# Routing and experts of a mixture layer joined in one unrolled block, three expert steps in flight

### What is the reference?

```python
u = _ln_t(t)                                             # layer norm without weights
logits = jnp.einsum('bsd,ed->bse', u, gate_w) + gate_b
probs = jax.nn.softmax(logits, axis=1)                   # over the 1024 tokens of a batch
vals, idx = jax.lax.top_k(probs.transpose(0, 2, 1), 8)   # each expert takes 8 tokens
pooled = jnp.einsum('bked,bke->bed', gathered, topv)     # weighted sum of the 8: one row
h = gelu(concat(pooled, 1) @ weight1[e])                 # 128+1 -> 512
out = concat(h, 1) @ weight2[e]                          # 512+1 -> 128
outputs[b, idx] += out * topv                            # back to the chosen tokens
t = t + outputs
```

### What does the change do?

Both functions become one, `mixture`, in one block without loops. Routing runs in 24 steps: each step works on different stages of up to three groups of tiles, and the softmax, ranking, turning and gathering of a set are placed 6 to 11 steps behind its first group. ScalarE normalizes three of a group's four tiles, VectorE one. The gathered product has 128 columns instead of 64. The ring holds 20 experts. The bias rows are loaded and turned at the start. In the expert part a step holds the first product of quad n, the transpose of quad n-1 and the second product of quad n-2. Results stay in SBUF: eight DMAs a quad, issued by ScalarE, move rows from `y_quad` to `y`, and the bias is added ahead of them. The return product uses 128 rows and 256 columns a matmul, 32 matmuls in place of 64. The result is written over `u` and stored from there by two queues. Three larger clears on GpSimd (`b2`, `pooled`, `y`) stand between the first groups.

```diff
-RING = 16
+RING = 20
...
-def route(nc, d, k, ring):
-def experts(nc, d, k, ring):
+def mixture(nc, d, k):
+    STEPS = GROUPS + 8
...
+        def at_step(n, lag):
+
+            s, rest_of = divmod(n - lag, 4)
+            return s if rest_of == 0 and 0 <= s < SETS else None
...
         @block.sync
...
+            sp.dma_start(b1_rows[:].rearrange("e p j -> e (p j)"), w1_d[:, C, :]).then_inc(b_loaded, 16)
+            for e in range(RING):
+                load_w1(sp, d, ring, e, e)
+                load_w2(sp, d, ring, e, e)
...
+            for q in range(TURN, QUADS):
+                sp.wait_ge(h_made, q - TURN + 1)
+                for r in range(QUAD):
+                    load_w1(sp, d, ring, QUAD * q + r, QUAD * (q % TURN) + r)
+                sp.wait_ge(y_made, q - TURN + 1)
+                for r in range(QUAD):
+                    load_w2(sp, d, ring, QUAD * q + r, QUAD * (q % TURN) + r)
+            for s in range(SETS):
+                for half in range(2):
+                    sp.wait_ge(summed, 4 * s + 2 * half + 2)
+                    sp.dma_start(out_tiles[4 * s + half], u[:, 16 * s + 4 * half:16 * s + 4 * half + 4, :]).then_inc(stored[0], 16)
...
         @block.tensor
...
+            def turn_u(g):
+                pe.wait_ge(unit_first, g + 1)
+                pe.wait_ge(unit_others, g + 1)
...
+                        last = nc.tensor.matmul(ps_d[:, 0, at:at + P], u[:, (2 * s + b) * TILES + i, :], turned_c[:, i // 4, i % 4, :],
+                                                start=(i == 0), stop=(i == TILES - 1))
...
+            for n in range(STEPS):
+                if 0 <= n - 2 < GROUPS:
+                    gate(n - 2)
+                s = at_step(n, 9)
+                if s is not None:
+                    turn_chosen(s)
+                if 0 <= n - 1 < GROUPS:
+                    turn_u(n - 1)
+                s = at_step(n, 10)
+                if s is not None:
+                    gather(s)
+
+            def hidden(q):
+                place, p = q % 2, QUAD * (q % TURN)
+                if q == 0:
+                    pe.wait_ge(pool_copied, SETS)
+                if q >= 2:
+                    pe.wait_ge(h_copied, q - 1)
+                for r in range(QUAD):
+                    pe.wait_ge(ring["w1_loaded"][p + r], 16 * (q // TURN) + 16)
+                    last = nc.tensor.matmul(ps_a[PAD * r:PAD * r + PAD, place, :], pooled[:, QUAD * q + r, :], w1[:, p + r, :], start=True, stop=True)
+                last.then_inc(h_made, 1)
+
+            def back(q):
+                place, p = q % 2, QUAD * (q % TURN)
+                pe.wait_ge(h_done, q + 1)
+                if q >= 2:
+                    pe.wait_ge(y_biased, q - 1)
+                for r in range(QUAD):
+                    pe.wait_ge(ring["w2_loaded"][p + r], 16 * (q // TURN) + 16)
+                    for j in range(H1):
+                        last = nc.tensor.matmul(ps_c[PAD * r:PAD * r + PAD, place, 0:C], h[:, place, j, r, :], w2[:, p + r, j, :], start=(j == 0), stop=(j == H1 - 1))
+                last.then_inc(y_made, 1)
+
+            def turn_h(q):
+                pe.wait_ge(h_copied, q + 1)
+                if q >= 2:
+                    pe.wait_ge(h_biased, q - 1)
+                for j in range(H1):
+                    last = transpose(nc, ps_b[:, q % 2, j * P:(j + 1) * P], h_raw[:, q % 2, j::H1], k["ident"][:])
+                last.then_inc(h_turned, 1)
+            for n in range(QUADS + 2):
+                if n < QUADS:
+                    hidden(n)
+                if 1 <= n <= QUADS:
+                    turn_h(n - 1)
+                if n >= 2:
+                    back(n - 2)
+            for i in range(2):
+                pe.wait_ge(y_moved[i], 16 * 2 * QUAD * (QUADS // 2))
+            spare = (ps_d, ps_a)
+            for v in range(4 * SETS):
+                s, i = v // 4, 2 * (v % 4)
+                if v >= 4:
+                    pe.wait_ge(summed, v - 3)
+                for x in range(2):
+                    last = nc.tensor.matmul(spare[v // 2 % 2][:, v % 2, 2 * C * x:2 * C * x + 2 * C], chosen[:, s, (i + x) * P:(i + x) * P + P], y[:, s, :],
+                                            start=True, stop=True)
+                last.then_inc(returned, 1)
 
         @block.scalar
...
+            def unit(g):
+                act.wait_ge(ready, g + 1)
+                for i in range(1, GROUP):
+                    last = nc.scalar.activation(u[:, GROUP * g + i, :], k["acc"][:, GROUP * g + i, :], ACT.Identity,
+                                                bias=shift[:, g % 2, i:i + 1], scale=rstd[:, g % 2, i:i + 1])
+                last.then_inc(unit_others, 1)
...
+            for n in range(STEPS):
+                if 0 <= n - 1 < GROUPS:
+                    unit(n - 1)
+                if 0 <= n - 2 < GROUPS:
+                    bias(n - 2)
+                s = at_step(n, 9)
+                if s is not None:
+                    chosen_copy(s)
+                if 0 <= n - 1 < GROUPS:
+                    u_copy(n - 1)
+                s = at_step(n, 6)
+                if s is not None:
+                    exps(s)
+                s = at_step(n, 11)
+                if s is not None:
+                    pooled_copy(s)
+
+            def h_copy(q):
+                act.wait_ge(h_made, q + 1)
...
+            def move(q):
+                act.wait_ge(y_biased, q + 1)
+                for r in range(QUAD):
+                    e = QUAD * q + r
+                    for par in range(2):
+                        act.dma_start(y[E * par + e:E * par + e + 1, :, C * par:C * par + C], y_quad[PAD * r + par:PAD * r + B:2, q % 2, :]).then_inc(y_moved[q % 2], 16)
...
+            for n in range(QUADS + 2):
+                if n < QUADS:
+                    h_copy(n)
+                if 1 <= n <= QUADS:
+                    gelu(n - 1)
+                if n >= 2:
+                    move(n - 2)
...
         @block.gpsimd
...
+            for g in range(GROUPS):
+                root(g)
+                if g == 0:
+                    pool.memset(b2[:], 0.0).then_inc(blank, 1)
+                if g == 1:
+                    pool.memset(pooled[:], 0.0).then_inc(blank, 1)
+                    pool.memset(y[:], 0.0).then_inc(blank, 1)
+            pool.wait_ge(picked, SETS)
+            pool.memset(prob[:], 0.0).then_inc(blank, 1)
...
         @block.vector
...
+            for n in range(STEPS):
+                if n < GROUPS:
+                    see(n)
+                if 0 <= n - 1 < GROUPS:
+                    unit(n - 1)
+                for part, lag in ((largest, 6), (rank, 7), (pick, 8)):
+                    s = at_step(n, lag)
+                    if s is not None:
+                        part(s)
...
+            def y_bias(q):
+                dve.wait_ge(y_made, q + 1)
+                if q >= 2:
+                    dve.wait_ge(y_moved[q % 2], 16 * 2 * QUAD * (q // 2))
+                nc.vector.tensor_tensor(y_quad[:, q % 2], ps_c[:, q % 2, 0:C], b2[:, q, :], ALU.add).then_inc(y_biased, 1)
+            for n in range(QUADS + 2):
+                if 1 <= n <= QUADS:
+                    h_bias(n - 1)
+                if n >= 2:
+                    y_bias(n - 2)
+            spare = (ps_d, ps_a)
+            for v in range(4 * SETS):
...
-    d["y"] = nc.dram_tensor("y", (B, E, C), F32, kind="Internal").ap()
```

More of the change, by code:

```diff
@@ L1357, in load_w1 @@
 def load_w1(sp, d, ring, e, r):
-    sp.dma_start(ring["w1"][:, r], d["L1_ffn_weight1"].rearrange("e c h -> (e c) h")[bass.ds(e * (C + 1), C), :]).then_inc(ring["w1_loaded"][r], 16)
+    sp.dma_start(ring["w1"][:, r], d["L1_ffn_weight1"][e, 0:C, :]).then_inc(ring["w1_loaded"][r], 16)
 def load_w2(sp, d, ring, e, r):
-    hid = 4 * P
-    sp.dma_start(ring["w2"][:, r], d["L1_ffn_weight2"].rearrange("e c h -> (e c) h")[bass.ds(e * (hid + 1), hid), :]
-                 .rearrange("(p j) c -> p j c", p=P)).then_inc(ring["w2_loaded"][r], 16)
@@ new lines, in load_w2, with rows_of @@
+    sp.dma_start(ring["w2"][:, r], d["L1_ffn_weight2"][e, 0:4 * P, :].rearrange("(p j) c -> p j c", p=P)).then_inc(ring["w2_loaded"][r], 16)
+def mixture(nc, d, k):
+    SETS = B // 2
+    QUADS = E // QUAD
+    TURN = RING // QUAD
+    H1 = 4
+    HID = H1 * P
+    STEPS = GROUPS + 8
+    with ExitStack() as ctx:
+        sb = lambda name, shape: ctx.enter_context(nc.sbuf_tensor("r_" + name, shape, F32))
+        sem = semaphores(nc, ctx, "r_")
+        ps = lambda name, shape: ctx.enter_context(nc.psum_tensor("r_" + name, shape, F32))
+        ring = {"w1": sb("ring_w1", [P, RING, HID]), "w2": sb("ring_w2", [P, RING, H1, C])}
+        for w in ("w1", "w2"):
+            ring[w + "_loaded"] = [sem(f"{w}_loaded{r}") for r in range(RING)]
+        w1, w2 = ring["w1"], ring["w2"]
+        u, u_t = sb("u", [P, ALL, C]), sb("u_t", [P, 2, GROUP * P])
+        stats, mean_var = sb("stats", [P, 2, GROUP, 6]), sb("mean_var", [P, 2, GROUP, 2])
```

(193 more changed lines are left out.)

227 lines of the change are left out of this document (15 added, 212 removed).

### What did one profiled run look like?

One profiled execution on the slowest core, in us unless ns is written; L12 is line 12 of the kernel. 1 busy time (PEld: TensorE's weight loads), 2 busy tenths in 40 slices (PEclk: granted clock), 3 DMA queues, 4 the chain that ended last, 5 costly groups with the idle time before them and its releaser, 6 DMA issues. The chain is left out here.

```text
span 3737.7 us, 63268 instructions
## 1 busy us (share of the span) xinstructions
PE 3588.8 (96%) x15420; PEld 2108.3 (56%) x15420; DVE 3112.2 (83%) x5939; ACT 3134.3 (84%) x11842; POOL 2705.2 (72%) x2666
## 2 busy tenths in 40 slices
PE   7999999999999999999999999998978999999877
PEld 4555555555555555555555555554446777777455
DVE  5999999999999999999999999995556777776531
ACT  6999999999999999999999999995656777777521
POOL 4787778878788787887888788784645888888500
PEclk9999999999999999999999999999977999999768
DMA  1000000000000000000001000000001121121226
GB/s 46 1 1 1 12 1 1 12 1 1 1 12 1 1 12 1 1 12 1 1 1 30 1 1 1 1 1 1 1 5 54 55 58 58 56 59 59 105 81 242
DMA packets 73716, 92.66 MB, mean 25 GB/s; under 512 B 9867, under 2 KB 37586, under 8 KB 73362
## 3 DMA queue, kind: packets, MB, share of 16 engines
q1 hardware_dynamic: 72050, 87.40, 7.7%
q10 hardware_dynamic: 1312, 1.31, 0.1%
HBM read 79.78 MB, written 4.72 MB: 23 GB/s over the span
## 5 line engine op out<-in xcount | busy, mean ns | idle before, releaser
L479 POOL TENSOR_TENSOR a_s<-a_s,a_row_inv 128x1024 f32<-128x1024 f32 x512 | 973.7, 1902 | 474.2 <-DVE a_row_inv L564 474.2
L424 ACT ACTIVATE a_s<-a_ps_s,a_minus_top 128x64 f32<-128x64 f32 x4096 | 1186.6, 325 | 13.4 <-DVE a_minus_top L518 4.9
L305 PE MATMUL a_ps_s<-a_x_k,a_q_t 128*128 128x512 f32 x2048 | 970.1, 596 | 12.9 <-ACT a_s L424 11.4
L316 PE MATMUL a_ps_u<-a_a_t,x_tok 128*128 128x512 f32 x2048 | 963.6, 593 | 0.8 <-ACT a_u_t L401 0.8
L424 ACT ACTIVATION_READ_ACCUMULATOR a_s<-a_ps_s,a_minus_top 128x1 f32 x3584 | 783.1, 219 | 0.0
L551 DVE TENSOR_TENSOR a_a_t<-a_ps_t,a_c_t 128x512 f32<-128x512 f32 x1024 | 653.6, 680 | 59.7 <-PE a_ps_t L36 57.9
L485 POOL TENSOR_TENSOR a_half_sum<-a_s 128x512 f32<-128x512 f32 x512 | 653.9, 1277 | 0.4 <-POOL a_part_sum L489 0.4
L36 PEld LDWEIGHTS a_ps_t<-ident,a_s 128*128 128x128 f32 x4096 | 479.3, 141 | 272.9 <-issue 269.2
L518 DVE TENSOR_REDUCE a_minus_top<-a_ps_s 128x16 f32<-128x1024 f32 x512 | 594.4, 1161 | 11.2 <-PE a_ps_s L305 11.2
L316 PEld LDWEIGHTS a_ps_u<-a_a_t,x_tok 128*128 128x128 f32 x2048 | 359.2, 190 | 410.6 <-issue 405.4
L437 ACT ACTIVATE a_s<-a_s 128x1024 f32<-128x1024 f32 x512 | 547.0, 1068 | 2.8 <-POOL a_s L479 2.8
(11 more groups left out here) (245 smaller groups left out, 5131.7 us busy)
## 6 DMA issues: line engine op xcount, KB each, us to landing
m_reach<-sums SPq DMA_DIRECT2D x128, 256.0 KB, 3.1
ring_w<-in_L_ffn_weight SPq DMA_DIRECT2D x128, 256.0 KB, 7.8
x_in<-in_x SPq DMA_DIRECT2D x8, 512.0 KB, 4.7
x_tok<-in_x SPq DMA_DIRECT2D x16, 256.0 KB, 6.1
m_c_t<-m_bc_t SPq DMA_DIRECT2D x32, 128.0 KB, 2.3
out<-e_out SPq DMA_DIRECT2D x16, 256.0 KB, 2.3
y<-e_y_quad ACTq DMA_DIRECT2D x64, 4.0 KB
s_w_qkv<-in_L_conv_wk ACTq DMA_DIRECT2D x1, 512.0 KB, 4.9
```

Of the source, the lines that this page charges most:

```text
L305: last = nc.tensor.matmul(ps_s[:, t % 2, half * 512:half * 512 + 512], q_t[:, u % 2, j * P:(j + 1) * P], x_k[:, b % 2, half * 512:half * 5 ...
L316: last = nc.tensor.matmul(ps_u[:], x_tok[:, b % 2, i, :], a_t[:, u % 2, i, :], start=(i == 0), stop=(i == TILES - 1))
L424: last = nc.scalar.activation(s[:, t % RING, g * L:(g + 1) * L], ps_s[:, t % 2, g * L:(g + 1) * L], ACT.Exp, bias=minus_top[:, t % 2, g:g ...
L479: pool.tensor_tensor(view, view, row_inv[:, t % 2, :, None].to_broadcast([P, F, L]), ALU.mult).then_inc(scaled1, 1)
```

### What were the times without the change?

| what | value |
|---|---|
| median of three runs | 3732.15 us |
| the profiled execution | 3739.45 us |
| its span | 3737.7 us |
| mean granted TensorE clock | 0.967 |
| PE, DVE, ACT, POOL busy, share of the span | 96%, 83%, 84%, 72% |
| DMA moved | 92.66 MB, mean 25 GB/s |

### What was predicted before the run?

It took TensorE and its exchange with ScalarE to bound routing, and TensorE to pace the experts with weights just keeping up. Gains of 20 + 12 + 2 + 3 = 37 us gave 3695 us, range 3676 to 3714.

### Did it help?

Faster: a run takes 0.97% less time than it did.

The changed kernel takes 3700.4 us (median of four, 3697.6 to 3701.9) where the one before takes 3735.3 us beside it: ratio 0.9903, 95% interval 0.9889 to 0.9918, or 35 us less.

What follows compares the result with a forecast made beforehand.

Steps and rivals of the forecast that it cites:

- Routing, forecast -20: From the scans' end to the first expert product: ranking hidden behind the groups, 113 us become 93, gain 20 us.
- The missing border: Between routing and experts: the separate bias load is gone, counted inside routing's gain of 20 us without its own size.
- The experts, forecast -12: First expert product to last result: three steps in flight let TensorE set the pace, 85.3 us become 73, gain 12.
- The way to the return product, forecast -2: From the last expert result to the return product: 6.8 us become about 4.5, gain 2 us.
- The return product, forecast -3: Last product of the kernel: same columns, so its 23.8 us stay or shrink a little where the clock holds, gain 3.
- The way to the other side: Routing and experts: low clock, 1 us waits, expert steps beyond 5.3 us give about 3745 us; chance of slower 0.03.

### Why was the prediction right in its sum and wrong in its parts?

The kernel became 35 us faster, and the forecast was 37. The main cause is that routing became 32.2 us shorter: from the last scan product to the first expert product it took 81.2 us, and 113.3 before. Three things made it so. One is the overlap of the softmax, ranking and gathering of the four sets with the sixteen groups. With the sets put back behind the groups, and nothing else, the stretch from the first gate product to the first expert product took 91.0 us, against 70.6 with the overlap and 105.5 before: 20.5 us in the profiled executions, 12 us by the medians, and 7 to 9 us by those two of its four executions whose mean clock was like the changed kernel's. The second is TensorE's clock in the sets, at 0.50 in all four gathers before (7.09 us each) and at 1.00 in all four now (3.7 to 3.8 us each); how much of it the overlap brings is not settled. The third is the border between the two blocks, 6.0 us before.

- **Routing, forecast -20, measured -32: the right mechanism, mis-sized.** The estimate was 7 us to the start, 55 us for 17 steps, 13 us for three sets' gathers and transposes and 18 us for the last set. In the same pieces the trace has some 9, 48, 15 and 9 us. The steps were shorter (a low-clock step 3.61 us, and 2.3 to 2.7 us at the high clock, for 3.8 and 3.1), and the last set's tail was half as long: behind the groups VectorE ranks the fourth set while TensorE gathers the third, and its gather runs at the high clock. That the clock stays high because ranking beside the groups leaves TensorE less idle is argued and not shown: with the sets behind the groups the first gather came after 6.9 us of idling and was mostly at the low clock (6.0 us), but the third was too (6.7 us) after 2.1 us, and 2.4 us ahead of the changed kernel's last gather did not bring the clock down.
- **The missing border, inside the same term.** It had cost 6.0 us. With the bias load alone put back there, 4.0 us came back at that place, but the start was 1.4 us quicker, and the time was 3701.7 against 3700.0 us, which is no difference that the comparison resolves.
- **The experts, forecast -12, measured -2.7: the step that failed.** An issue is ScalarE's instruction that starts one DMA, and a quad is the four experts of a step. The prediction took ScalarE's eight issues a quad to cost 2.7 us together, 0.34 each, and let TensorE's 4.2 us set the step. That is the price of an issue into DRAM with constant addresses (0.33 us in the kernel before); the changed kernel's issues go from SBUF to SBUF. Such an issue took 0.61 us, so eight of them and what ScalarE does between them filled 5.1 us, and ScalarE's queue stands in the chain from 3591 to 3673 us. With the eight moves a quad sent to DRAM instead (which leaves the experts' share out of the output) an issue took 0.34 us and the experts 76.6 us in place of 82.7; with each move taking eight whole rows from SBUF to SBUF, the share left out again, it took 0.66 us and they took 88.7. The forecast of 73 us for the issue that was assumed was 3.6 us too low, because the weights do not keep up, where the prediction had them just keep up: with the short issues TensorE's weight loads waited 11.1 us for the DMA at 395 GB/s, and a step went from 3.9 to 5.3 us and more.
- **The way to the return product, forecast -2, measured +1.3.** The same cause: ScalarE has two quads' issues in front of it at the end, sixteen in 9.7 us, and the return product waits for the last.
- **The return product, forecast -3, measured -7.3: the right hint, mis-sized.** The columns are the same, and the clock rose some 5 us after it began, while it had stayed at 0.50 throughout before. The larger matmuls are not the reason: with 64 rows and 128 columns a matmul in the changed kernel the clock rose as well and the product took 12.3 us. What kept it low before, with TensorE busy 23.75 of 23.78 us, is not settled.
- **The two errors cancel.** Routing and return gave 17 us more than forecast, experts and the way to the return product 13 us less. That the sum of 37 us came so near is in good part luck.
- **The way to the other side did not come.** It had low clock through routing, waits of 1 us a step, and expert steps beyond 5.3 us. The clock rose 29 us after the first gate product; a low-clock step took 3.61 us in the changed kernel, less than the 3.70 before; the expert step, 5.1 us, came closest.

The Trainium skill, page "TensorE: Matmul & The Clock Gate", Part 1, says that the clock is halved by idleness and comes back with sustained work. The fall agrees here: in the changed kernel it went from 1.00 to 0.50 in the 8 us without matmuls ahead of the return product. The rise agrees for the return product of the changed kernel, some 5 us after its start. It does not for that of the kernel before, where TensorE was busy for 23.75 of 23.78 us and the clock stayed at 0.50, nor for the groups, where TensorE was 73 to 83% busy (2.93 to 3.31 of 4 us) and the clock stayed at 0.50 from 3512 to 3540 us.

### What carries over to other kernels?

Serial small work on one engine is worth placing beside a loop that another engine bounds: four sets of 12.5 us, 50 us in a row, added 21 us once three of them were ranked beside the groups. Price a DMA issue by a row with the same destination and the same issuing engine; twice as many issues of another kind can take back what the deeper pipeline gives. When one limit is lifted, put a number on the next one (here the weights at 5.3 to 5.7 us a step) before the gain is summed.

### What did the runs show of the hardware?

- An issue on ScalarE's queue took 0.34 us for eight rows of 512 B into DRAM, 0.61 us for four such rows into one SBUF partition, and 0.66 us for eight rows into eight SBUF partitions, the last two also with no other queue at work.
- The moment at which TensorE's clock rises in the groups differs between nearly equal programs: some 3 us after the first gate product with a fall back 14 us later (with the bias load put back behind routing), some 29 us after it in the changed kernel, some 33 us after it in the kernel before, and some 47 us after it with the sets behind the groups.
- The return product of the kernel before ran its 23.8 us at 0.50 with TensorE busy throughout; with matmuls of the same size in the changed kernel the clock rose some 5 us after the start.
- In the return product, matmuls of 64 rows and 128 columns whose two halves of the rows alternate got through the same sums faster than half as many of 128 rows and 256 columns: 12.3 us against 16.4 us in all, each with some 5 us at the low clock first.
